# Attention iterations written out, maxima rows placed by ScalarE, TensorE's fp32 work in seven blocks

### Which function is being tuned?

```python
q = (x @ Wq + bq).reshape(B, S, H, Dh).transpose(0, 2, 1, 3)   # B 16, S 256, H 16, Dh 8
k = (x @ Wk + bk).reshape(B, S, H, Dh).transpose(0, 2, 1, 3)
v = (x @ Wv + bv).reshape(B, S, H, Dh).transpose(0, 2, 1, 3)
q = apply_rope(q, rope)
k = apply_rope(k, rope)
scores = jnp.einsum('bhqd,bhkd->bhqk', q, k) / math.sqrt(Dh)
attn = jax.nn.softmax(scores, axis=-1)
out = jnp.einsum('bhqk,bhkd->bhqd', attn, v)
...
x = x + attention(layernorm(x))
x = x + (shared_expert(layernorm(x)) + top2_experts(layernorm(x))) / 3
```

### Which lines change?

All iterations are written out, with plain numbers as indices. Second-norm rows and their transposes go straight to their final tensors, so GpSimd's copies (`keep_tokens`) and their semaphore are gone. The maxima rows are made by a plain product with the identity on partitions 96 to 127, and ScalarE writes them into group 0's operand; one broadcasting transfer copies them to the other three groups, and the mask picks each group's rows there, so `head` now contracts 128 rows. On TensorE the fp32 work of an iteration stands in other places among the score products.

```diff
-                    for g in range(G):
-                        sp.dma_start(QK[KA:KB, ph, 0, g, :].bitcast(F32), MT[8 * g:8 * g + 8, :].bitcast(F32)).then_inc(sh_ok[g], 16)
+                    sp.dma_start(QK[KA:P, ph, 0, 1:G, :].bitcast(F32),
+                                 QK[KA:P, ph, 0, 0:1, :].bitcast(F32).broadcast_to([P - KA, G - 1, S])).then_inc(sh_ok, 16)
...
-            def keep_tokens(t):
-
-                pool.wait_ge(xf_ok, t + 1)
-                pool.tensor_copy(XF[:, bass.ds(t * S, S)], xf)
-                pool.tensor_copy(XN2[:, tiles(t), :], xn2).then_inc(keep_ok, 1)
...
-                    act.activation(MT[:, :], ps[0:32, PM, 0:S], ACT.Copy).then_inc(mts_ok, 1)
+                    act.activation(QK[KA:P, ph, 0, 0, :], ps[KA:P, PM, 0:S], ACT.Copy).then_inc(mts_ok, 1)
...
-                    if slot == 0 and scores:
+                    if slot == 1 and front and scores:
+                        tokens_evac()
+                    if slot == 1 and scores:
                         maxima_evac()
...
-                    if h % J == 0:
-                        pe.wait_ge(sh_ok[h // J], (b + 1) * 16)
+                    if h == 0:
+                        pe.wait_ge(mts_ok, b + 1)
+                    elif h == J:
+                        pe.wait_ge(sh_ok, (b + 1) * 16)
...
-                                  KZ[0:KB, pb, g, j, kt * P:(kt + 1) * P], QK[0:KB, pb, 0, g, :],
+                                  KZ[:, pb, g, j, kt * P:(kt + 1) * P], QK[:, pb, 0, g, :],
...
-                        last = pe.transpose(ps[0:32, PM, a * P:(a + 1) * P],
-                                            MHL[:, a, :, :, :].rearrange("p g l j -> p (g l j)").bitcast(F32), ident)
+                        last = mm(ps[KA:P, PM, a * P:(a + 1) * P],
+                                  MHL[:, a, :, :, :].rearrange("p g l j -> p (g l j)").bitcast(F32), ident,
+                                  start=True, stop=True)
...
                 unit(0); head(0)
+                unit(1); head(1)
                 if scores:
                     front_tokens()
-                unit(1); head(1); maxima_rows(); heads(2)
+                maxima_rows(); heads(2)
                 unit(2); head(2); unit(3)
                 if scores:
-                    queries()
-                head(3); unit(4)
-                if scores:
-                    keys()
-                head(4)
+                    queries(); keys()
+                head(3); unit(4); head(4)
+                unit(5); head(5)
+                unit(6); head(6)
+                unit(7)
                 if scores:
                     values()
-                unit(5); head(5)
-                unit(6); head(6)
-                unit(7); heads(3); head(7)
+                heads(3); head(7)
                 unit(8); head(8)
-                unit(9); head(9); rows_0()
-                unit(10); head(10); rows_1()
-                unit(11); heads(0); head(11)
-                if not dyn and i in ROUTE_AT:
+                unit(9); head(9)
+                unit(10); head(10); rows_0(); rows_1()
+                unit(11); head(11)
+                unit(12); heads(0)
+                if i in ROUTE_AT:
                     routing_rows()
-                unit(12); attention_T(); head(12)
+                attention_T(); head(12)
                 unit(13); head(13); output(); second_tokens()
                 unit(14); head(14)
-                unit(15); heads(1); head(15); gate_logits()
+                unit(15); heads(1); gate_logits(); head(15)
```

More of the change, by code:

```diff
@@ L44 @@
 KA = 96
-KB = 104
 NBUF = 3
@@ L53 @@
 C_MASK = C_IDENT + P
-C_BEFORE = C_MASK + J
+C_BEFORE = C_MASK + G * J
 C_ONES = C_BEFORE + P
@@ L88, in layer_kernel @@
         rstd2 = sb("rstd2", [P, TT])
-        tok = sb("tok", [P, 7 * P])
+        tok = sb("tok", [P, 3 * P])
         rcs = sb("rcs", [P, 2, 2, S])
@@ L183, in layer_kernel @@
         mts_ok = sem("mts_ok")
-        sh_ok = [sem(f"sh_ok{g}") for g in range(G)]
+        sh_ok = sem("sh_ok")
         sb_ok = sem("sb_ok")
@@ L223, in layer_kernel, with mask @@
         ident = cst[:, C_IDENT:C_IDENT + P]
-        def mask(j):
-            return cst[:, C_MASK + j:C_MASK + j + 1]
+        def mask(g, j):
+            return cst[:, C_MASK + g * J + j:C_MASK + g * J + j + 1]
         before = cst[:, C_BEFORE:C_BEFORE + P]
@@ L243, in layer_kernel, with run @@
         ROUTE_AT = {NB - 2: 0, NB - 1: 1}
-        KEPT = NBUF * 3 - 2
         ROUTE_BANK = (PM, SA)
         def tiles(b):
-            return bass.ds(b * TT, TT)
+            return slice(b * TT, b * TT + TT)
         def stages(i):
             return (0 <= i + 2 < NB, 0 <= i + 1 < NB, 0 <= i < NB, 0 <= i - 1 < NB, 0 <= i - 2 < NB)
[L255 to L265, removed]
+        def run(iteration):
+            for i in range(-2, NB + 2):
+                iteration(i, i % NBUF, stages(i))
         block = ctx.enter_context(nc.Block())
@@ L283, in _, with iteration @@
             load_tokens(2)
-            def iteration(i, ph, has, _):
+            def iteration(i, ph, has):
                 front, _, scores, _, _ = has
@@ L309, in iteration @@
                             stack(g, r)
-                if isinstance(i, int) and i == -2:
+                if i == -2:
                     load_tokens(3)
-                if isinstance(i, int) and i in ZERO_AT:
+                if i in ZERO_AT:
                     sp.wait_ge(zeros_ok, 1)
@@ L315, in iteration @@
                         sp.dma_start(xz_v[g][:, lo * D:hi * D], ZEROS[:, 0:(hi - lo) * D]).then_inc(zero_st, 16)
-                if not isinstance(i, int) or NBUF <= i < NBUF + NEX:
+                if NBUF <= i < NBUF + NEX:
                     e = bass.ds(i - NBUF, 1)
@@ L319, in iteration @@
                     sp.dma_start(dn_raw[:, e, :, :], w_down[:, e, :, :]).then_inc(wld, 16)
-            run(sp, iteration)
+            run(iteration)
             def tiles_through(k):
@@ L413, in add_bias @@
             def add_bias(f):
-                if isinstance(f, int) and f == 0:
+                if f == 0:
                     pool.wait_ge(bb_ok, 1)
@@ L436, in pad_keys, with iteration @@
                 pool.tensor_tensor(KZ[:, pf, g, 0, :], QK[:, pf, 1, g, :].bitcast(F32),
-                                   mask(0).broadcast_to([P, S]), op=ALU.mult)
+                                   mask(g, 0).broadcast_to([P, S]), op=ALU.mult)
                 for j in range(1, J):
                     last = pool.tensor_scalar(KZ[:, pf, g, j, :], QK[:, pf, 1, g, :].bitcast(F32),
-                                              mask(j), 1.0, ALU.mult, ALU.mult)
+                                              mask(g, j), 1.0, ALU.mult, ALU.mult)
                 last.then_inc(kz_ok, 1)
-            def keep_tokens(t):
-                pool.wait_ge(xf_ok, t + 1)
-                pool.tensor_copy(XF[:, bass.ds(t * S, S)], xf)
-                pool.tensor_copy(XN2[:, tiles(t), :], xn2).then_inc(keep_ok, 1)
-            def iteration(i, ph, has, _):
+            def iteration(i, ph, has):
                 front, _, _, _, gates = has
-                dyn = not isinstance(i, int)
                 if gates:
-                    if dyn or i >= 3:
+                    if i >= 3:
                         pool.wait_ge(xn2_ok, i - 2)
                     root(i - 2, mv2, rstd2, nbias2, mvs2, rr2, rs2)
-                if dyn or -1 <= i < NB - 3:
+                if -1 <= i < NB - 3:
                     pool.wait_ge(xn_ok, i + 3)
                     first_root(i + 3)
-                if not dyn and i == -2:
+                if i == -2:
                     pool.wait_ge(xn_ok, 1)
@@ L462, in iteration @@
                 f, pf = i + 2, (ph + 2) % NBUF
-                if front and (dyn or i != -1):
+                if front and (i != -1):
                     rotate(f)
                     low_part(f)
-                if front and (dyn or i != -2):
+                if front and (i != -2):
                     add_bias(f)
-                if not dyn and i == -2:
+                if i == -2:
                     rotate(1)
-                if dyn or 3 <= i < KEPT + 3:
-                    keep_tokens(i - 3)
-                if not dyn and NB - 1 <= i <= NB:
+                if NB - 1 <= i <= NB:
                     if i == NB - 1:
@@ L479, in iteration @@
                         pad_keys(f, pf, g)
-                        if not dyn and i == -2 and g == 1:
+                        if i == -2 and g == 1:
                             low_part(1)
-                if not dyn and i == -2:
+                if i == -2:
                     add_bias(f)
-                if not dyn and i == 0:
+                if i == 0:
                     pool.memset(ZEROS, 0.0).then_inc(zeros_ok, 1)
-            run(pool, iteration)
+            run(iteration)
             for n in range(12, 2 * GT[0]):
@@ L514, in evac_heads @@
                 act.wait_ge(pv_ok, b * G + 2 * half + 2)
```

(85 more changed lines are left out.)

14 lines of the change are left out of this document (4 added, 10 removed).

### What does the profiler show before the change?

The page is one execution under the profiler, slowest core; times in us unless marked ns, Lnnn a source line. Parts: engine busy times, 40 slices in busy tenths (PEclk is TensorE's granted clock), DMA queues, the critical chain, the costliest instruction groups (busy, mean ns, idle before and its releaser), DMA issues. The chain is left out here.

```text
span 523.2 us, 12524 instructions
## 1 busy us (share of the span) xinstructions
PE 478.3 (91%) x3679; PEld 371.1 (71%) x3679; DVE 375.2 (72%) x919; ACT 298.0 (57%) x738; POOL 350.0 (67%) x581
## 2 busy tenths in 40 slices
PE   3589999999999999989999699588999999999994
PEld 2336777776677677766777466346999999999663
DVE  5388688878878878877888878426766568767446
ACT  2115668767767776876787458432555555555310
POOL 5695887778587867857766504777777277157671
PEclk9659999999999999999999889969999999999998
DMA  5431154313222312524321100113444355344532
GB/s 153 113 89 46 37 165 138 87 51 92 54 59 77 90 36 60 184 75 133 88 61 39 30 0 24 43 45 102 124 135 130 110 145 146 96 142 123 151 91 76
DMA packets 55144, 47.62 MB, mean 91 GB/s; under 512 B 7600, under 2 KB 49712, under 8 KB 55088
## 3 DMA queue, kind: packets, MB, share of 16 engines
q1 hardware_dynamic: 50992, 38.53, 26.5%
q0 software_dynamic: 4096, 8.40, 5.4%
HBM read 16.35 MB, written 17.43 MB: 65 GB/s over the span
## 5 line engine op out<-in xcount | busy, mean ns | idle before, releaser
L834 DVE TENSOR_REDUCE MX<-ps 128x2 f32<-128x512 f32 x256 | 169.6, 687 | 51.3 <-PE ps L1117 48.4
L544 ACT ACTIVATE PR<-ps 128x512 f32<-128x512 f32 x256 | 146.8, 597 | 71.1 <-PE ps L1134 69.8
L1117 PE MATMUL ps<-KZ,QK 96*128 96x512 f32 x256 | 119.9, 475 | 12.6 <-DVE MX L834 7.5
L1134 PE MATMUL ps<-QK,KZ 104*128 104x256 f32 x512 | 114.6, 308 | 4.1 <-DMA QK<-MT 2.5
L1134 PEld LDWEIGHTS ps<-QK,KZ 104*128 104x128 f32 x512 | 89.9, 191 | 36.7 <-issue 17.3
L1380 PE MATMUL ps<-tok,VX 128*128 128x128 f32 x680 | 90.1, 276 | 2.1 <-DVE VX L1027 1.9
L408 POOL DMA_INDIRECT PR<-ys,SLOT x64 | 63.0, 984 | 42.6 <-DMA ys<-late 22.5
L439 POOL TENSOR_SCALAR KZ<-QK,cst 128x256 fp32r<-128x256 f32 x192 | 88.6, 477 | 0.0
L1380 PEld LDWEIGHTS ps<-tok,VX 128*128 128x128 f32 x680 | 82.6, 192 | 2.9 <-DVE VX L1027 2.8
L391 POOL DMA_INDIRECT xs<-XN,SLOT x64 | 62.8, 981 | 19.6 <-issue 19.6
L1117 PEld LDWEIGHTS ps<-KZ,QK 96*128 96x128 f32 x256 | 51.0, 200 | 30.2 <-DVE MX L834 13.4
(11 more groups left out here) (125 smaller groups left out, 632.0 us busy)
## 6 DMA issues: line engine op xcount, KB each, us to landing
QK<-HL SPq DMA_DIRECT2D x192, 64.0 KB, 2.0
HL<-xs SPq DMA_DIRECT2D x27, 192.0 KB
ys<-late SPq DMA_DIRECT2D x27, 192.0 KB
xs<-XF SPq DMA_DIRECT2D x8, 512.0 KB, 3.7
up_raw<-in_w_up SPq DMA_DIRECT2D x9, 256.0 KB, 2.8
out<-X SPq DMA_DIRECT2D x8, 256.0 KB, 2.7
xs<-XF SPq DMA_DIRECT2D x3, 448.0 KB, 3.4
dn_raw<-in_w_down SPq DMA_DIRECT2D x9, 128.0 KB, 2.6
```

The source lines that it names most:

```text
L544: act.activation(PR[:, h % 8, :, :], ps[:, SB + (pb + h) % 3, :].rearrange("p (a t) -> p a t", a=TT), ACT.Exp, scale=SCALE).then_inc(ex_ok, 1)
L834: dve.tensor_reduce(MX[:, qt, 2 * hp:2 * hp + 2], ps[:, SA + u % 2, :].rearrange("p (h k) -> p h k", h=2), op=ALU.max, axis=AX.X).then_inc ...
L1117: mm(ps[:, SA + u % 2, :], QK[0:KA, pa, 0, g, qt * P:(qt + 1) * P], KZ[0:KA, pa, g, j:j + 2, :], start=True, stop=True).then_inc(sa_ok, 1)
L1134: last = mm(ps[:, SB + (pb + h) % 3, kt * S:(kt + 1) * S], KZ[0:KB, pb, g, j, kt * P:(kt + 1) * P], QK[0:KB, pb, 0, g, :], start=True, sto ...
```

### How long did it take before?

| What | Value |
| --- | --- |
| Median of three runs | 525.69 us (525.08 to 526.97) |
| The profiled execution's own time | 525.02 us |
| Its span in the profile | 523.2 us |
| TensorE products busy | 478.3 us (91%) |
| VectorE busy | 375.2 us (72%) |
| ScalarE busy | 298.0 us (57%) |
| GpSimd busy | 350.0 us (67%) |
| Maxima products (L1117), 256 | 119.9 us, 475 ns each |
| Score products (L1134), 512 | 114.6 us, 308 ns each |
| Maxima reduces (L834), 256 | 169.6 us, 687 ns each |
| Exponentials (L544), 256 | 146.8 us, 597 ns each |

### What was predicted before the run?

In the attention stage TensorE was taken as the nearest limit, VectorE close behind, with two PSUM banks shared between them. 525.7 - 5.7 (writing out) - 1 (transfers) + 10 (gathering) gave 529 us, range 517 to 538.

### Did it help?

Change in run time: +3.0%.

The changed kernel takes 541.21 us (540.29 to 542.01, four runs) against 525.38 us for the kernel before in the same comparison. The ratio is 1.0301, with a 95% interval from 1.0264 to 1.0338. The forecast was 529 us, with a range up to 538: the direction was right, the size was not.

The account below looks back on a forecast made before the run.

Parts of the forecast that it names:

- VectorE's supply: Attention stage: with the key product ahead of maxima product 4, reduce 4 starts about 0.5 us later and the two-bank ring empties.
- The rival: TensorE's gap after fp32 work is a real 0.09 us switch; six fewer per iteration save 7.5 us: 512.5 us; chance of faster 0.36.
- the gathering's term: TensorE's gathered fp32 work in the attention stage costs 0.7 us more per iteration, about 10 us over some 14 full iterations.
- the later reduce: VectorE's reduce 4 starts later because the key product comes ahead of maxima product 4: 0.5 us per iteration.
- the displaced value product: On TensorE the value product stands behind the wait it filled during reduce 4, keys' rotation and reduce 5: 0.4 us per iteration.
- fewer blocks: Gathering fp32 work on TensorE saves little, perhaps 0.2 us an iteration, since fp32 work drains rather than switches.
- the ring of two banks: Two PSUM banks shared between TensorE's maxima products and VectorE's reduces; said to run empty behind every long block.
- The gain from writing out: Six looped iterations at 18.64 us, written out 17.68 us and without GpSimd copies: about 5.7 us come back.
- The gain from the transfers: In the attention stage the first four heads no longer wait for a transfer: estimated at 1 us.

### Why the direction was right and the size wrong

**The main cause** is the new order of TensorE's work in the attention stage. With that order undone, and ScalarE's two copies that go with it, but the written-out iterations, the direct buffers and the new way of the maxima rows kept, the kernel took 522.2 us, 0.4% less than the kernel before, where the whole change takes 541.2 us, 3.0% more. An iteration takes 19.24 us with the gathered order and 17.84 us with the old one. Added up, experiments that moved work on TensorE alone account for 1.16 us of these 1.40 us.

**The mechanism was forecast rightly.** The prediction said that VectorE's supply would suffer, because only two PSUM banks lie between the maxima products and their reduces. An iteration has 16 of each, numbered from 0. With the key product ahead of maxima product 4, reduce 4 starts 0.45 us late, and reduce 4, the keys' rotation and reduce 5 run in a chain that holds maxima product 7. The value product, which had filled that wait, stands behind it. With the key product alone put back an iteration took 0.53 us less (534.1 us in all), with the value product alone 0.44 us less (536.1 us), with both 0.9 us less (528.9 us): two separate costs that add up.

**The rival was wrong.** The prediction's strongest way to a faster kernel, 512.5 us, took the later start of an fp32r product behind fp32 work for a switch of about 0.09 us, to be saved six times an iteration. Queries and keys take 1.10 us each with a score product behind them; gathered, with one score product behind both, they take 1.97 us, which is 1.10 + 1.10 us less one score product (0.235 us). Nothing is left for a switch, which fits the prediction's reading that the fp32 work runs to its end there. The Trainium skill, "TensorEngine Tiling (Array Packing)", section "Key Properties", says that changing the tiling mode drains TensorE. An iteration has four groups of 128x32 heads products in either order, so gathering leaves the changes of mode as they are, and no run here shows what one costs.

**The step that failed is the size of the gathering's term:** 0.7 us an iteration were forecast, and 1.40 us measured. The 0.7 us were 0.5 us for the later reduce and 0.4 us for the displaced value product, less 0.2 us saved by fewer blocks. The first two are right: together they measured 0.9 us. The saving does not show. And the other gathered blocks were left out of the sum, though the prediction says that the ring of two banks runs empty behind every long block: the two rows' transposes together, with the first heads' product one maxima product later, cost 0.26 us more (537.0 us with that part alone put back), and 0.24 us more lie around the gate logits and the maxima's rows, not separated further. Over the 16 sequences, from the first to the last transposes of maxima rows, the traces show 290.2 us with the gathered order and 274.0 us with the old one: 16.2 us, where 10 us were forecast. Twelve iterations carry it, not the 14 that the prediction counted.

**The gain from writing out** was forecast at 5.7 us, from six looped iterations. With the order undone these six are 4.5 us shorter than in the kernel before. It was not the loop alone, either: with the loop alone written out, all but one of them took 18.2 to 18.3 us, 0.3 to 0.4 us less than looped, and 17.70 us came only with the first second norm that bypasses the single staging buffers. The prediction said that a written-out iteration has no copies by GpSimd; the one that it read still has them, but ScalarE no longer waits for them. A part goes back to the maxima rows, whose full products take twice the instructions of the transposes: from maxima product 0 to 2, which holds them, it is 2.75 us with the order undone, and 2.56 us in a written-out iteration of the kernel before. The prediction names this loss but leaves it out of its sum.

**The gain from the transfers** was forecast at 1 us, for the first four score products, which no longer wait for one. It came, and larger. Two written-out iterations behind the loop took 19.6 and 18.2 us in the kernel before and are 1.7 and 0.4 us shorter with the order undone. In them TensorE had waited for the transfers, 1.65 us in the first (the row below) and 0.28 us in the second, and 0.61 us more in the last sequence's score products. No such wait is left in the changed kernel's trace.

```profile
225.41 0.50 PE L1134 MATMUL ps<-QK,KZ 104*128 104x256 f32 x2 [1.65 <-DMA QK<-MT]
```

Over all 16 sequences the stretch took 278.8 us before and 274.0 us with the order undone, 4.8 us less; the iterations at its two ends and the maxima rows take back 1.8 us of the 6.6 us that these eight iterations gain.

**A term was missing: the start.** ScalarE's first copy of transposed tokens now stands behind the norm of the second sequence in its queue. The two timelines of ScalarE's start, the kernel before first, then the changed one; L529 and L501 are the copy, L509 and L481 the norm.

```profile
7.08 0.38 ACT L529 ACTIVATE late<-ps 128x256 f32<-128x256 f32 x1 [0.84 <-PE ps L1176]
9.74 0.88 ACT L509 ACTIVATE tok<-X,nbias,rstd 128x128 f32<-128x128 f32 x2 [2.27 <-POOL nbias L379]
```

```profile
9.70 0.88 ACT L481 ACTIVATE tok<-X,nbias,rstd 128x128 f32<-128x128 f32 x2 [3.50 <-POOL nbias L361]
10.48 0.36 ACT L501 ACTIVATE late<-ps 128x256 f32<-128x256 f32 x1
```

The copy comes 3.4 us later, and the first projections with it (10.89 us instead of 7.52 us). The first transposes of maxima rows start at 40.89 us instead of 36.85 us, 4.0 us later. All kernels with the changed ScalarE code have this late copy. With the order undone the transposes start at 39.27 us, so 1.6 us of the 4.0 us belong to the order, and 2.4 us to the rest, the late copy most likely; putting that line alone back was not tried.

The spans close with these terms. Without the order: 523.2 + 2.4 (start) - 4.8 (writing out, transfers and maxima rows) = 520.8 us, the span with the order undone. The order adds 1.6 (start) + 16.2 (iterations) + 0.5 (all that follows) = 18.3 us, which makes 539.1 us.

### What carries over to other kernels?

Where two engines share a short ring of buffers, work of one of them that looks like an interruption may be what fills its wait: before gathering it, look on the timeline at what the other engine does meanwhile, and add up each moved block, not only the first ones. A late start behind another kind of product is not proof of a cost of switching: compare the time from a block's first start to the next unit of steady work, with the blocks apart and together.

### What did the runs show of the hardware that was not expected?

fp32 and fp32r products follow each other on TensorE without a cost that these traces can show: two projections take the same time in one block (1.97 us with one score product) as in two (1.10 us each with one), at a granted clock of 1.00, the 2.4 GHz level, in both stretches. The Trainium skill, "Perfetto Trace Analysis", section "Matmuls", advises to rotate products through PSUM banks so that reading one overlaps the next product. This case agrees: in the changed kernel reduce 2 starts at 194.22 us, and maxima product 3 in the other bank at 194.27 us. It adds that with two banks the overlap ended here where a block between two maxima products outlasted the reduces in hand: queries and keys took 1.7 us (1.97 us less a score product of 0.235 us), and VectorE idled 0.45 us ahead of reduce 4.
